# A decoder of four layers on one core: halving the exponentials of the 16-head attentions on GpSimd, inverting on VectorE, turning the inverses on TensorE

## The chip, the cores and the metric

One core of a Trainium2 chip runs the whole program in one launch. The metric is the program's device time in microseconds; lower is better.

## The reference

The program is a decoder with four layers of three parts (attention, cross attention, feed-forward), each followed by a layer norm over `x + part(x)`; x has 8 sequences of 128 tokens with 128 features. Three of the twelve parts contain the same kind of 16-head attention with head size 8, and the change touches those alone:

```python
# L1_xattn: mask over keys; L2_xattn: no mask; L2_ffn's first half: rotary positions, causal mask
scores = einsum('bhqd,bhkd->bhqk', q, k) / sqrt(8)
scores = where(mask, -1e15, scores)
attn   = softmax(scores, axis=-1)          # 8 sequences x 16 heads x 128 queries x 128 keys
ctx    = einsum('bhqk,bhkd->bhqd', attn, v)
out    = ctx.reshape(b, s, 128) @ Wo + bo
```

## The kernel before, in words

The program is written out by engine: TensorE (`pe`), ScalarE (`act`), VectorE (`dve`), GpSimd (`pool`) and SyncE each have one list of instructions in order, and semaphores hold the lists together. The order of the work is the order in which the functions are called in each list; nothing is planned by a cost. `wait("_x", n)` holds the engine's list until the semaphore of that name has counted n in this attention.

The three attentions are called `x1` (L1_xattn, with a mask for each sequence), `x2` (L2_xattn, no mask) and `f2` (L2_ffn, causal mask and rope). They run one after the other with other parts between them, by the same functions: `narrow_tensor` (line 546), `narrow_scalar` (659) and `narrow_vector` (706); f2 also uses `narrow_rope_vector` (686) and `narrow_rope_gpsimd` (699).

The work is in 16 waves: batch b (a sequence, 0 to 7) and half v (8 of the 16 heads), w = 2b + v. A wave takes these steps:

- TensorE, `scores` (lines 566 to 576): for x1 and f2 two matmuls that put the mask into PSUM (571), then four with 32 rows each (574); banks 2v and 2v+1.
- VectorE, `maxima` (709 to 717): the maximum of each head's 128 scores (712), then the subtraction from PSUM into `a_p[:, v]` in SBUF (716). The subtraction of wave w waits until wave w-2 has been transposed out of the same half of `a_p`.
- ScalarE, `exps` (667 to 669): the exponential in place, with the scale 8 ** -0.5.
- TensorE, `turn` (578 to 583): eight transpositions of 128x128 into banks 4 and 5.
- ScalarE, `copies` (671 to 674): banks 4 and 5 into `a_pt`.

When both halves of a batch are copied, TensorE does `weigh` (585 to 594), 16 matmuls with the values, and `total` (596 to 602), 16 matmuls with ones, which put the sum of each head's exponentials into PSUM in the transposed layout, eight rows for each head. VectorE's `outputs` (719 to 724) takes the reciprocal of the totals (721) and the product (723) into `a_oT`; the last step is the matmul with `wo` (636).

TensorE's list in loop b: scores of batch b+1, half 0, which wait for the subtraction of wave 2b; `weigh(b-1)`; `turn` of wave 2b; scores of batch b+1, half 1; `total(b-1)`; `turn` of wave 2b+1. ScalarE's list: exponential of wave w+1, then the copy of wave w. VectorE's: maxima and subtraction of wave 2b; `outputs(b-2)` and, in x1 alone, a piece of the rounding of the next part's weights (`four_bits`, 2146 to 2169); maxima and subtraction of wave 2b+1. GpSimd does nothing within the three attentions.

`link` (172) gives a VectorE instruction a semaphore and waits for it at once. `fill` (277) issues matmuls of zeros whose results nobody reads.

Of the kernel before, what the change touches and what calls it, by code (L numbers as in the profile page):

```python
# [91 lines left out]
def program(nc, xT_in, ctxT_in, ctx_in, mask_in, pack_in, sel8_in, count_in, empty_in, caus_in, identb_in,  # L92
# [5 lines left out]
    with ctx:  # L98
# [37 lines left out]
        raw_bo, bo = small[:, 56:60], small[:, 60:64]  # L136
        wsum = sb("wsum", [P, B])
# [25 lines left out]
        def bank(n):  # L163
            return ps[:, n, :]
# [164 lines left out]
        a_mx = A(12288, 2, NH // 2)  # L329
        a_rec = A(12304, 2, P)  # L330
        a_v = A(12672, B, NH, 4 * HD)
# [156 lines left out]

        CREDIT = {"a_pt": 1, "m_down": 1}

        def credited(eng, *names):
            for name in names:
# [7 lines left out]
                "a_pt": WAVES, "a_weighed": B, "a_rec": B, "a_oT": B, "a_rope_k": 0, "a_rope_q": 0,  # L500
# [45 lines left out]
        def narrow_tensor(pe, t, qsrc, rope, mask, wo, done="y_ready"):  # L546
# [56 lines left out]

            wait("_kb0", GH)
# [7 lines left out]
            for b in range(B):  # L612
                for v in range(2):
                    w = 2 * b + v
                    if b + 1 < B:
# [5 lines left out]
                        wait("_z", w + 1)  # L621
                        scores(b + 1, v)
# [3 lines left out]
                    if b > 0:  # L626
                        (total if v else weigh)(b - 1)
                    turn(v, w)
            weigh(B - 1)
# [29 lines left out]
        def narrow_scalar(act, t, rope, scale, bq=None):  # L659
# [17 lines left out]
            for b in range(B):  # L677
                for v in range(2):
# [3 lines left out]
                    copies(b, v, w)  # L682

        ROPED = ((4, 6), (2, 4))

        def narrow_rope_vector(dve, t, restore_x):

            wait = waits(dve, t)
            for p in range(2):
                for k, (proj, part) in enumerate((("_kproj", "_rope_k"), ("_qproj", "_rope_q"))):  # L690
                    wait(proj, p + 1)
                    for m, tab in enumerate(("cos", "sin")):
                        nc.vector.tensor_tensor(a_rope[:, k, m, p].rearrange("p (b t) -> p b t", b=HB),
                                                bank(ROPED[p][k] + m).rearrange("p (b t) -> p b t", b=HB),
                                                W(tab).unsqueeze(1).to_broadcast([P, HB, P]), ALU.mult).then_inc(R(t, part), 1)
# [10 lines left out]
        def narrow_vector(dve, t, meanwhile=None):  # L706
            wait = waits(dve, t)

            def maxima(v, w):
                wait("_scores", w + 1)  # L710
                sc = ps[:, 2 * v:2 * v + 2, :].rearrange("p a (g k) -> p (a g) k", g=4)
                nc.vector.tensor_reduce(a_mx[:, v], sc, AX.X, ALU.max).then_inc(R(t, "_mx"), 1)  # L712
                wait("_mx", w + 1)
                if w >= 2:
                    wait("_turned", w - 1)
                nc.vector.tensor_tensor(a_p[:, v], sc, a_mx[:, v].unsqueeze(2).to_broadcast([P, NH // 2, P]),  # L716
                                        ALU.subtract).then_inc(R(t, "_z"), 1)
# [1889 lines left out]
```

## Time and profile before

| what | value |
|---|---|
| median of 3 runs | 948.28 us |
| lowest and highest | 948.22 and 954.27 us |
| span of the profiled execution | 948.7 us |
| TensorE (matmul) busy in that execution | 882.5 us, 93% |
| VectorE, ScalarE, GpSimd busy | 670.6, 556.3, 182.2 us |

No other time is given for the profiled execution than its span. "Busy" counts an engine's instructions; a matmul's end is modelled. The views of the trace used below are: busy time by stretch, one line's instructions, the chain of waits (followed back from the last instruction), the order in time, and groups of instructions by line and form. Engines are PE = TensorE, PEld = its weight loads, DVE = VectorE, ACT = ScalarE, POOL = GpSimd.

### The profile page before, as it was taken

What the parts mean: (1) busy time and instruction counts of PE and PEld (TensorE: products, weight loads), DVE (VectorE), ACT (ScalarE), POOL (GpSimd) and SP (SyncE); (2) the same over time, 40 slices, a digit from 0 to 9 for tenths busy, and PEclk for the clock granted to TensorE, in tenths of its full rate; (3) what the DMA queues carried; (4) which work ended last, traced back from release to release, by engine and by line L of the source; (5) the groups of instructions that cost most, each with busy time, mean ns of one, the idle gap of its engine ahead of it and who ended that gap; (6) DMA issues with size and microseconds to landing.
All of it is one profiled execution on the core that took longest, in us unless ns stands there. A gap on an engine that the chain in (4) does not pass through costs nothing.

```text
span 948.7 us, 15321 instructions
## 1 busy us (share of the span) xinstructions
PE 882.5 (93%) x5199; PEld 572.2 (60%) x5219; DVE 670.6 (71%) x1123; ACT 556.3 (59%) x963; POOL 182.2 (19%) x157
## 2 busy tenths in 40 slices
PE   8999998999789888989899988999999999999997
PEld 4576645666535543445545554676446888888885
DVE  4566627777778849658858845542347999999996
ACT  5356624555655547366656541232476888888886
POOL 0111012332000000000020006335100443334430
PEclk9999999999999999999999999999999999999999
DMA  9000001111000000000000052401106999999982
GB/s 358 10 1 0 0 1 34 34 33 64 1 1 2 1 1 1 0 1 1 2 1 2 1 210 74 135 23 52 61 1 156 243 242 239 233 242 245 239 226 67
DMA packets 27746, 76.76 MB, mean 81 GB/s; under 512 B 4464, under 2 KB 10864, under 8 KB 27264
## 3 DMA queue, kind: packets, MB, share of 16 engines
q1 hardware_dynamic: 26448, 73.50, 28.2%
q0 software_dynamic: 1248, 2.57, 0.8%
q8 instruction: 34, 0.56, 0.3%
q14 instruction: 16, 0.13, 0.1%
HBM read 72.31 MB, written 5.27 MB: 82 GB/s over the span
## 4 chain that ended last, share of the span: by engine, by line
PE 69%; DVE 17%; ACT 9%; issue 3%; DMA 1%; SPq 0%; POOL 0%; DVEq 0%; another core or an unknown queue 0%; ACTq 0%; POOLq 0%
PE ps L743 9%; PE ps L745 9%; PE ps L744 9%; PE ps L1106 4%; PE ps L582 3%; PE ps L574 3%; PE ps L1122 2%; PE ps L599 2%; PE ps L593 2%; PE ps L280 2%; DVE arena L712 2%; PE ps L1386 2%; PE ps L217 2%; DVE arena L716 2%; DVE parts L777 2%
## 5 line engine op out<-in xcount | busy, mean ns | idle before, releaser
L743 PE MATMUL ps<-parts 128*128 128x512 f32 x416 | 169.0, 406 | 7.0 <-DVE parts L957 3.4
L745 PE MATMUL ps<-parts 128*128 128x512 f32 x416 | 162.3, 390 | 0.0
L744 PE MATMUL ps<-parts 128*128 128x512 f32 x416 | 162.2, 390 | 0.0
L773 ACT ACTIVATE parts<-ps 128x512 fp32r<-128x512 f32 x192 | 115.1, 600 | 61.2 <-PE ps L745 32.9
L777 DVE TENSOR_TENSOR parts<-ps,parts 128x512 fp32r<-128x512 f32 x192 | 132.5, 690 | 7.2 <-ACT parts L773 1.5
L2394 DVE TENSOR_TENSOR ps<-ps,arena 128x512 f32<-128x512 f32 x156 | 108.3, 694 | 3.6 <-DMA arena<-m_comb 2.5
L743 PEld LDWEIGHTS ps<-parts 128*128 128x128 f32 x416 | 78.2, 188 | 36.7 <-DVE parts L777 9.7
L1930 ACT ACTIVATE ps<-ps 128x512 f32<-128x512 f32 x156 | 90.8, 582 | 2.9 <-PE ps L745 0.4
L761 POOL TENSOR_TENSOR parts<-ring,zeros 128x1024 fp32r<-128x1024 f32 (+2 forms) x36 | 50.8, 1421 | 214.3 <-PE ps L745 177.3
L745 PEld LDWEIGHTS ps<-parts 128*128 128x128 f32 x416 | 78.1, 188 | 16.7
L744 PEld LDWEIGHTS ps<-parts 128*128 128x128 f32 x416 | 78.2, 188 | 15.2 <-issue 0.5
L669 ACT ACTIVATE arena<-arena 128x1024 f32<-128x1024 f32 x48 | 50.8, 1057 | 57.6 <-DVE arena L716 57.6
L280 PE MATMUL ps<-zeros 128*128 128x512 bf16 x279 | 68.8, 394 | 4.6 <-ACT arena L1848 1.9
L712 DVE TENSOR_REDUCE arena<-ps 128x8 f32<-128x1024 f32 x48 | 58.4, 1217 | 9.3 <-PE ps L574 9.1
L766 POOL TENSOR_TENSOR parts<-ring,parts 128x1024 fp32r<-128x1024 f32 (+2 forms) x36 | 63.9, 1785 | 2.2
L716 DVE TENSOR_TENSOR arena<-ps,arena 128x1024 f32<-128x1024 f32 x48 | 58.8, 1225 | 4.0 <-PE ps L582 2.4
L673 ACT ACTIVATE arena<-ps 128x1024 f32<-128x1024 f32 x48 | 48.7, 1015 | 16.0 <-PE ps L582 15.3
L582 PE MATMUL ps<-pack,arena 128*128 128x128 f32 x384 | 52.3, 279 | 4.0 <-ACT arena L673 4.0
L280 PEld LDWEIGHTS ps<-zeros 128*128 128x128 bf16 x294 | 28.6, 101 | 43.3 <-issue 14.7
L574 PE MATMUL ps<-arena 32*128 32x512 f32 x192 | 53.7, 639 | 1.0 <-DVE arena L716 0.9
L582 PEld LDWEIGHTS ps<-pack,arena 128*128 128x128 f32 x384 | 41.2, 141 | 17.2 <-issue 14.5
L1781 ACT ACTIVATE arena<-ps,arena 128x256 f32<-128x256 f32 x64 | 29.5, 474 | 28.2 <-DVE arena L2039 28.2
(447 smaller groups left out, 1402.0 us busy)
## 6 DMA issues: line engine op xcount, KB each, us to landing
arena<-m_comb SPq DMA_DIRECT2D x156, 256.0 KB, 5.6
ring<-m_in SPq DMA_DIRECT2D x20, 512.0 KB
arena<-m_in SPq DMA_DIRECT2D x4, 1408.0 KB
pack<-pack_in SPq DMA_DIRECT2D x1, 2058.5 KB, 10.2
ring<-m_up_in SPq DMA_DIRECT2D x8, 256.0 KB
slots_x<-empty_in SPq DMA_DIRECT2D x1, 1491.6 KB
pack<-pack_in SPq DMA_DIRECT2D x1, 1186.0 KB, 14.7
pack<-pack_in SPq DMA_DIRECT2D x1, 1149.5 KB, 12.3
```

What stands on the lines that cost most here:

```text
L280: nc.tensor.matmul(bank(spare), zeros[:, 0:P], zeros[:, :], start=True, stop=True, skip_group_check=True)
L574: ins = mm(bank(r), a_q[at, b * P:(b + 1) * P], a_kb[at, :, b * P:(b + 1) * P], start=mask is None, stop=True, skip_group_check=True, tile ...
L582: ins = nc.tensor.transpose(ps[:, 4 + n // 4, (n % 4) * P:(n % 4 + 1) * P], a_p[:, v, n, :], ident)
L712: nc.vector.tensor_reduce(a_mx[:, v], sc, AX.X, ALU.max).then_inc(R(t, "_mx"), 1)
L716: nc.vector.tensor_tensor(a_p[:, v], sc, a_mx[:, v].unsqueeze(2).to_broadcast([P, NH // 2, P]), ALU.subtract).then_inc(R(t, "_z"), 1)
L743: nc.tensor.matmul(dst, w_high, x_high, start=start, stop=False, skip_group_check=True)
L744: nc.tensor.matmul(dst, w_high, x_low, start=False, stop=False, skip_group_check=True)
L745: return nc.tensor.matmul(dst, w_low, x_high, start=False, stop=stop, skip_group_check=True)
L773: nc.scalar.activation(m_hh[0:rows, p], ps[0:rows, src, :], ACT.Copy).then_inc(R(t, "_hh"), 1)
L777: nc.vector.tensor_tensor(m_hl[0:rows, p], ps[0:rows, src, :], m_hh[0:rows, p], ALU.subtract).then_inc(R(t, "_hl"), 1)
L1930: A_(bank(2 + p) if sent else t_sg[:, p], bank(2 + p), ACT.Silu).then_inc(R("m3", "_silu"), 1)
L2394: V.tensor_tensor(bank(hidden_bank(j, p, lead)), bank(2 + p), half(t_c[:, slot], p), ALU.mult).then_inc(R("m3", "_hid"), 1)
```

## The change

The sums of the exponentials for batches 0 to 6 no longer come from TensorE's `total`. GpSimd adds the two halves of each head's 128 exponentials, then the halves of the result, and once more (128 to 64 to 32 to 16 elements for each head, three instructions a wave, `narrow_sums_gpsimd`). VectorE's new `inverse(b-1)`, at the end of loop b, sums the 16 that are left, inverts the 16 sums, and writes each of them eight times into `a_inv` (128 x 128). TensorE transposes `a_inv` after `turn` of wave 2b+1 (`turn_inverse`), ScalarE copies the result from PSUM (`spread_inverse`, at the end of its loop b), and VectorE's `outputs` for these batches waits for that copy and does the product alone. Batch 7 keeps `total` and VectorE's reciprocal.

Further: the subtraction waits for the halving of wave w-2 as well; it is now an addition of the negated maximum, and stays on VectorE. The scale 8 ** -0.5 moves from the exponential into q (a scaled bias made early in the program, or the rope products of q). Scores of batch b+1 wait for the exponential of wave w, too.

```diff
@@ narrow_tensor
+            def turn_inverse(b):
+                wait("_rec", b + 1)
+                nc.tensor.transpose(ps[:, 6 + b % 2, P:2 * P], a_inv[:, b % 2, :], ident).then_inc(R(t, "_weighed"), 1)
...
                         wait("_z", w + 1)
+                        wait("_p", w + 1)
                         scores(b + 1, v)
...
-                    if b > 0:
-                        (total if v else weigh)(b - 1)
+                    if b > 0 and v == 0:
+                        weigh(b - 1)
                     turn(v, w)
+                    if b > 0 and v == 1:
+                        turn_inverse(b - 1)
@@ narrow_scalar
-                    nc.scalar.activation(half(a_q, p), bank(2 + p), ACT.Identity, bias=bq).then_inc(R(t, "_q_ready"), 1)
+                    nc.scalar.activation(half(a_q, p), bank(2 + p), ACT.Identity, bias=bq, scale=SCALE8).then_inc(R(t, "_q_ready"), 1)
...
-                nc.scalar.activation(a_p[:, v], a_p[:, v], ACT.Exp, scale=scale).then_inc(R(t, "_p"), 1)
+                nc.scalar.activation(a_p[:, v], a_p[:, v], ACT.Exp).then_inc(R(t, "_p"), 1)
+
+            def spread_inverse(b):
+                wait("_weighed", b + 1)
+                nc.scalar.activation(a_rec[:, b % 2], ps[:, 6 + b % 2, P:2 * P], ACT.Copy).then_inc(R(t, "_spread"), 1)
...
             exps(0, 0)
             for b in range(B):
                 for v in range(2):
                     w = 2 * b + v
                     if w + 1 < WAVES:
                         exps(1 - v, w + 1)
                     copies(b, v, w)
+                if b > 0:
+                    spread_inverse(b - 1)
@@ narrow_vector
-                nc.vector.tensor_reduce(a_mx[:, v], sc, AX.X, ALU.max).then_inc(R(t, "_mx"), 1)
+                nc.vector.tensor_reduce(a_nmx[:, v], sc, AX.X, ALU.max, negate=True).then_inc(R(t, "_mx"), 1)
                 wait("_mx", w + 1)
                 if w >= 2:
                     wait("_turned", w - 1)
+                    wait("_added", 3 * w - 5)
...
+            def inverse(b):
+                wait("_added", 6 * b + 6)
+                wait("_p", 2 * b + 2)
+                link(nc.vector.tensor_reduce(a_sum[:, b % 2], a_eighth[:, b % 2], AX.X, ALU.add))
+                link(nc.vector.reciprocal(a_one, a_sum[:, b % 2].rearrange("p v m -> p (v m)")))
+                nc.vector.tensor_copy(a_inv[:, b % 2].rearrange("p (h d) -> p h d", d=HD),
+                                      a_one.unsqueeze(2).to_broadcast([P, NH, HD])).then_inc(R(t, "_rec"), 1)
...
             def outputs(b):
                 wait("_weighed", b + 1)
-                nc.vector.reciprocal(a_rec[:, b % 2], ps[:, 6 + b % 2, P:2 * P]).then_inc(R(t, "_rec"), 1)
-                wait("_rec", b + 1)
+                if b < B - 1:
+                    wait("_spread", b + 1)
+                else:
+                    nc.vector.reciprocal(a_rec[:, b % 2], ps[:, 6 + b % 2, P:2 * P]).then_inc(R(t, "_rec"), 1)
+                    wait("_rec", b + 1)
                 nc.vector.tensor_tensor(a_oT[:, b * P:(b + 1) * P], ps[:, 6 + b % 2, 0:P], a_rec[:, b % 2],
                                         ALU.mult).then_inc(R(t, "_oT"), 1)
...
                     maxima(v, 2 * b + v)
+                if b > 0:
+                    inverse(b - 1)
@@ new
+        def narrow_sums_gpsimd(pool, t):
+            wait = waits(pool, t)
+            for b in range(B - 1):
+                for v in range(2):
+                    w = 2 * b + v
+                    wait("_p", w + 1)
+                    nc.gpsimd.tensor_tensor(a_half, a_p[:, v, :, 0:64], a_p[:, v, :, 64:128], ALU.add).then_inc(R(t, "_added"), 1)
+                    wait("_added", 3 * w + 1)
+                    nc.gpsimd.tensor_tensor(a_quarter, a_half[:, :, 0:32], a_half[:, :, 32:64], ALU.add).then_inc(R(t, "_added"), 1)
+                    wait("_added", 3 * w + 2)
+                    if b >= 2:
+                        wait("_rec", b - 1)
+                    nc.gpsimd.tensor_tensor(a_eighth[:, b % 2, v], a_quarter[:, :, 0:16], a_quarter[:, :, 16:32], ALU.add).then_inc(R(t, "_added"), 1)
@@ vector, early in the program
+            V.tensor_scalar(scaled_bq[:, 0:1], W("x1_bq"), SCALE8, None, ALU.mult)
+            V.tensor_scalar(scaled_bq[:, 1:2], W("x2_bq"), SCALE8, None, ALU.mult)
```

In `narrow_rope_vector` the products become `scalar_tensor_tensor` with the constant 8 ** -0.5 for q and 1.0 for k. GpSimd's list gets `narrow_sums_gpsimd` of x1 behind its memset of the values' zeros, that of x2 behind the copies for L2_attn, and that of f2 behind `narrow_rope_gpsimd`.

## Rows read from the trace of the kernel before

**Rows 1.** The page's first line
```profile
span 948.7 us, 15321 instructions
```

**Rows 2.** Busy us by stretch (x1, x2, f2): PE, PEld, DVE, ACT, POOL, clock, DMA, GB/s
```profile
284.20:326.48 42.28, 39.96 (x534) 23.94 (x536) 38.06 (x43) 23.29 (x23) 0.00 (x0) 1.00 0.01 2
432.70:468.72 36.02, 34.63 (x500) 21.87 (x503) 33.40 (x35) 23.29 (x23) 0.00 (x0) 1.00 0.01 2
505.42:545.56 40.14, 39.03 (x522) 23.67 (x524) 33.41 (x34) 23.29 (x23) 0.00 (x0) 1.00 0.01 2
```

**Rows 3.** Line 716 in the same stretches: ns, first and last start us
```profile
L716 DVE TENSOR_TENSOR arena<-ps,arena x12: 1224/1225/1226, 284.2 to 326.5; 128x1024 f32<-128x1024 f32 x12
...
L716 DVE TENSOR_TENSOR arena<-ps,arena x12: 1224/1225/1225, 432.7 to 468.7; 128x1024 f32<-128x1024 f32 x12
...
L716 DVE TENSOR_TENSOR arena<-ps,arena x12: 1224/1224/1226, 505.4 to 545.6; 128x1024 f32<-128x1024 f32 x12
```

**Rows 4.** Chain that ended last, x2: start us, us, engine and line
```profile
440.96 1.04 PE ps L582 x8
...
442.02 1.03 ACT arena L673
...
443.10 1.08 PE ps L593 x32
444.18 1.02 PE ps L582 x8
445.21 1.06 PE ps L574 x4
446.26 1.01 PE ps L599 x32
```

**Rows 5.** The same view, f2
```profile
505.31 0.43 PE ps L571 x2
```

**Rows 6.** Order in time, x2: start us, us, engine, line, operation, idle before
```profile
441.03 0.96 DVE L721 RECIPROCAL arena<-ps 128x128 f32<-128x128 f32 x1 [0.25 <-PE ps L599]
...
442.02 0.29 DVE L723 TENSOR_TENSOR arena<-ps,arena 128x128 f32<-128x128 f32 x1
...
442.23 1.21 DVE L712 TENSOR_REDUCE arena<-ps 128x8 f32<-128x1024 f32 x1
...
443.48 1.23 DVE L716 TENSOR_TENSOR arena<-ps,arena 128x1024 f32<-128x1024 f32 x1
...
444.62 1.22 DVE L712 TENSOR_REDUCE arena<-ps 128x8 f32<-128x1024 f32 x1
444.74 1.06 ACT L669 ACTIVATE arena<-arena 128x1024 f32<-128x1024 f32 x1 [1.69 <-DVE arena L716]
...
445.70 1.01 ACT L673 ACTIVATE arena<-ps 128x1024 f32<-128x1024 f32 x1
```

**Rows 7.** Small VectorE operations: form, count, busy us, mean ns
```profile
L2117 DVE TENSOR_REDUCE arena<-arena 128x4 f32<-128x512 f32 x2 | 1.4, 686 | 0.1
...
L1219 DVE TENSOR_REDUCE arena<-arena 128x8 f32<-128x64 f32 x1 | 0.2, 220 | 0.0
...
L821 DVE RECIPROCAL arena<-arena 128x8 f32<-128x8 f32 x1 | 0.2, 203 | 0.0
...
L2067 DVE COPY small<-pack 128x1 f32<-128x1 f32 x1 | 0.1, 144 | 0.0
```

**Rows 8.** ScalarE from PSUM, 128x128
```profile
L1172 ACT ACTIVATE arena<-ps 128x128 f32<-128x128 f32 x23 | 6.4, 278 | 36.8 <-PE ps L1122 30.2 <-remote 3.5 <-issue 3.1
```

**Rows 9.** GpSimd additions
```profile
L766 POOL TENSOR_TENSOR parts<-ring,parts 128x256 fp32r<-128x256 f32 x8 | 5.9, 737 | 0.0
L704 POOL TENSOR_TENSOR arena<-arena 128x512 f32<-128x512 f32 x4 | 5.1, 1275 | 91.1 <-DVE arena L693 91.1
```

**Rows 10.** Columns as rows 2: 370 to 378 us, idle and lower clock
```profile
370.00:372.00 2.00, 0.34 (x2) 0.00 (x0) 2.00 (x1) 2.00 (x3) 0.00 (x0) 1.00 0.00 0
...
376.00:378.00 2.00, 1.78 (x6) 0.62 (x5) 2.00 (x3) 1.70 (x2) 0.00 (x0) 0.50 0.00 0
```

More of the change, by code:

```diff
@@ L136, in program @@
         raw_bo, bo = small[:, 56:60], small[:, 60:64]
+        scaled_bq = small[:, 6:8]
         wsum = sb("wsum", [P, B])
@@ L328, in program @@
         a_k = A(11264, T)
-        a_mx = A(12288, 2, NH // 2)
+        a_nmx = A(12288, 2, NH // 2)
         a_rec = A(12304, 2, P)
+        a_sum = A(12560, 2, 2, NH // 2)
+        a_inv = A(20352, 2, P)
+        a_one = A(12592, NH)
+        a_half = A(20864, NH // 2, HD * 8)
+        a_quarter = A(21376, NH // 2, HD * 4)
+        a_eighth = A(21632, 2, 2, NH // 2, HD * 2)
         a_v = A(12672, B, NH, 4 * HD)
@@ L485, in bankb @@
             return ps[:, n, :].bitcast(BF16)
+        SCALE8 = HD ** -0.5
         CREDIT = {"a_pt": 1, "m_down": 1}
@@ L657, in narrow_values_scalar, with narrow_scalar @@
             ins.then_inc(R(t, "_v_ready"), 1)
-        def narrow_scalar(act, t, rope, scale, bq=None):
+        def narrow_scalar(act, t, rope, bq=None):
             wait = waits(act, t)
@@ L692, in narrow_rope_vector @@
                     for m, tab in enumerate(("cos", "sin")):
-                        nc.vector.tensor_tensor(a_rope[:, k, m, p].rearrange("p (b t) -> p b t", b=HB),
-                                                bank(ROPED[p][k] + m).rearrange("p (b t) -> p b t", b=HB),
-                                                W(tab).unsqueeze(1).to_broadcast([P, HB, P]), ALU.mult).then_inc(R(t, part), 1)
+                        nc.vector.scalar_tensor_tensor(out=a_rope[:, k, m, p].rearrange("p (b t) -> p b t", b=HB),
+                                                       in0=bank(ROPED[p][k] + m).rearrange("p (b t) -> p b t", b=HB), scalar=SCALE8 if k else 1.0,
+                                                       in1=W(tab).unsqueeze(1).to_broadcast([P, HB, P]),
+                                                       op0=ALU.mult, op1=ALU.mult).then_inc(R(t, part), 1)
                     if p == 0:
@@ L704, in narrow_rope_gpsimd, with narrow_vector @@
                     nc.gpsimd.tensor_tensor(half(dst, p), a_rope[:, k, 0, p], a_rope[:, k, 1, p], ALU.add).then_inc(R(t, ready), 1)
-        def narrow_vector(dve, t, meanwhile=None):
+        def narrow_vector(dve, t, link, meanwhile=None):
             wait = waits(dve, t)
@@ L1274, in sorted_vector @@
                     diagonals()
-        SCALE8 = HD ** -0.5
         @block.sync
@@ L1842, in _ @@
             piece(act, "x1_bq")
-            narrow_scalar(act, "x1", False, SCALE8, W("x1_bq"))
+            narrow_scalar(act, "x1", False, scaled_bq[:, 0:1])
             folded_norm_scalar(act, 4, bo[:, 1:2])
@@ L1889, in _ @@
             piece(act, "x2_bq")
-            narrow_scalar(act, "x2", False, SCALE8, W("x2_bq"))
+            narrow_scalar(act, "x2", False, scaled_bq[:, 1:2])
             twin_norm_scalar(act, 7, "rms1", eps_rms, 1.0 + 1e-6, hsum, 2, bias=bo[:, 2:3])
@@ L1896, in _ @@
             narrow_spread_scalar(act, "f2", 1)
-            narrow_scalar(act, "f2", True, SCALE8)
+            narrow_scalar(act, "f2", True)
             act.wait_ge(S("f2_x2"), 2)
@@ L2169, in four_bits @@
                         V.tensor_tensor(W("l2_w" + part), W("l2_w" + part), r_now[:, k, :], ALU.subtract).then_inc(S("l2_folded"), 1)
-            narrow_vector(dve, "x1", four_bits)
+            narrow_vector(dve, "x1", link, four_bits)
             residual_norm_vector(dve, 4, bo[:, 1:2])
@@ L2309, in _ @@
             residual_norm_vector(dve, 6, meanwhile=scale_weights)
-            narrow_vector(dve, "x2")
+            narrow_vector(dve, "x2", link)
             for p in range(2):
@@ L2322, in _ @@
             narrow_rope_vector(dve, "f2", restore_x)
-            narrow_vector(dve, "f2")
+            narrow_vector(dve, "f2", link)
             wait_x(dve, 8)
@@ L2457, in _ @@
             G.memset(a_vflat, 0.0).then_inc(S("a_zeros"), 1)
+            narrow_sums_gpsimd(pool, "x1")
             wait_x(pool, 6)
@@ L2465, in _ @@
                               half(xT, p).rearrange("p (b t) -> p b t", b=HB)[:, :, 0:P - 1]).then_inc(S("l2_prev"), 1)
+            narrow_sums_gpsimd(pool, "x2")
             narrow_rope_gpsimd(pool, "f2")
+            narrow_sums_gpsimd(pool, "f2")
             sorted_gpsimd(pool)
```

6 lines of the change are left out of this document (3 added, 3 removed).

## The prediction

> **What bounds the kernel now.** The profiled execution spans 948.7 us [rows 1]. I read first the busy time by stretch, to see which engine has room in the three attention stages. Over the stretch of twelve waves that repeats itself in each stage (x1, x2, f2), TensorE is busy 39.96 of 42.28 us, 34.63 of 36.02 and 39.03 of 40.14; VectorE 38.06, 33.40 and 33.41; ScalarE 23.29 in each; GpSimd nothing [rows 2]. So TensorE is nearly full, VectorE stands close behind it (in x1 beside it), and GpSimd is free. The stretches are set by the subtraction of line 716: the fifth and the sixteenth of a stage begin at their ends [rows 3].
>
> The chain of waits of x2 shows one batch (two waves): transposes 1.04, ScalarE's copy 1.03, weighing 1.08, transposes 1.02, scores 1.06, totals 1.01: with small gaps 6.3 us, five of the six pieces TensorE's [rows 4]. f2 has a masking matmul pair of 0.43 before each scores [rows 5]. The totals are on the path: taking them away frees 1.01 us per batch of TensorE. The order in time of VectorE and ScalarE in x2 shows what comes right behind: reciprocal to product 0.99, product to maxima 0.21, maxima to subtraction 1.25, subtraction to maxima 1.14, so 0.99 + 0.21 + 1.25 + 1.14 + 1.25 + 1.14 = 5.98 of those 6.3 us [rows 6].
>
> **The change part by part.** Call a batch's waves 2b and 2b+1; an exponential, a copy and a transposition have the number of their wave.
>
> *TensorE.* It loses line 599's totals for seven of eight batches (1.01 us each) and gets one transposition, an eighth of the 1.02 us of eight [rows 4]: 0.13. Its work per batch becomes 6.3 - 1.0 + 0.1 = 5.4 us in x2 and 0.86 more, 6.3, in x1 and f2. Alone this would be worth 0.9 us a batch.
>
> *VectorE.* It loses the reciprocal of 128x128 (0.99 to the next start) and gets the function inverse: a reduction of 256 elements to 16, a reciprocal of 16 and a spread copy of 128. The reduction: 0.220 us at 64 elements and 0.686 at 512 [rows 7] give about 0.42 at 256. The reciprocal: between 0.203 at 8 elements [rows 7] and 0.958 us at 128 [rows 6]; some 0.25. The copy: between 0.144 at one element [rows 7] and the 0.29 of a 128x128 product [rows 6]; some 0.2, of which the last tenth runs beside the next instruction. With two waits on its own results I take 0.88 in all; bounds 0.6 and 1.1. So VectorE gains next to nothing: 0.99 out, 0.88 in. The subtraction becomes an addition of the negated maximum, same shape, cost nothing; leaving the scale out of the exponentials, nothing.
>
> The rows say that a wait on the own result costs: 1.25 us from maxima to subtraction with such a wait, 1.14 from subtraction to maxima without, for instructions of the same length [rows 6]. The Trainium skill, "VectorE: DVE Perf Modes", section "The DRAIN you can't avoid", says that a semaphore behind each VectorE operation costs nothing extra. By the rows the two waits in inverse cost 0.2 us a batch, by the page none; the page's sum would be 0.2 lower in each of fifteen periods, 3 us in all. The trace disagrees with the page here.
>
> *The new wait for ScalarE.* This part decides. For batches 0 to 6 the product in outputs(b-2) no longer waits for TensorE's totals but for ScalarE's spread_inverse(b-2). VectorE comes to it in loop b, right behind subtraction 2b. ScalarE is a queue in order: its loop b-1 ends with exponential 2b, copy 2b-1, spread_inverse(b-2). Exponential 2b can't start before subtraction 2b has ended. So whatever TensorE does, VectorE, having ended subtraction 2b, must wait for an exponential, a copy and the spread. Behind the waiting product stand in VectorE's queue the maxima and subtraction of wave 2b+1, inverse, and wave 2b+2; behind them all the rest. Before, the reciprocal in that place waited 0.25 us for the totals [rows 6].
>
> The period is now a closed chain, from the start of subtraction 2b to that of 2b+2:
> - subtraction to the start of the exponential: 1.26 (443.48 to 444.74) [rows 6]
> - exponential to copy on ScalarE: 0.96 (444.74 to 445.70) [rows 6]
> - copy to spread: 1.01 less the same overlap, 0.92 (the copy is in [rows 6])
> - spread of 128x128 from PSUM: 0.28 as line 1172 [rows 8], and 0.02 to VectorE: 0.30
> - product to maxima 0.21, maxima to subtraction 1.25, to the next 1.14, inverse 0.88, maxima to subtraction 1.25 [rows 6, 7]
> Sum 8.17 us, whichever mask the stage has. It is above TensorE's 5.4 or 6.3, so the relief of TensorE is worth nothing. It holds in every loop from b = 2 to b = 7.
>
> From the fifth to the sixteenth subtraction there are five periods and the half with the wait (1.26 + 0.96 + 0.92 + 0.30 + 0.21 + 1.25 = 4.90): 5 x 8.17 + 4.90 = 45.75 us.
> - x2: 36.02 before [rows 2], + 9.7
> - f2: 40.14 before, + 5.6
> - x1: VectorE also has the weight rounding there, 38.06 - 33.40 = 4.7 us [rows 2]; it stands behind the product, so it hides nothing: 50.5 against 42.28, + 8.2
> Sum + 23.5.
>
> *Scores wait for the exponential too.* In the first waves, where scores are just in time, each is held up to one exponential (1.06 us). Between 0 and 1.1 a stage; I take 0.3 in x2 and 0.7 in the two masked stages, where TensorE has less room: + 1.7. Behind a held scores on TensorE stand weighing and transpositions. Later it costs nothing: in 8.17 us the exponential is long there.
>
> *GpSimd's halving.* 512, 256 and 128 outputs a wave: 1.28 and 0.74 us for the first two [rows 9], some 0.45 for the last, 2.5 a wave and 5.0 a batch, with waits 5.2. Under 8.17, hence hidden. Subtraction w also waits for the halving of w-2, which ends some 1.3 us behind exponential w-2, two waves earlier.
>
> *The rest.* Two small VectorE operations early (0.15 us each, 0 to 0.3 together), the rope products with a constant scale (0), the last batch as before, the tail behind the sixteenth subtraction as before. I put 0.
>
> Total: 23.5 + 1.7 = 25.2 us. The profiled execution's 948.7 us [rows 1] become 973.9. The median of the runs shown is 948.28, 0.4 below, so I predict 973.5 us, slower by 2.7%.
>
> **The rivals.**
> *A, the clock falls as well (chance 0.12).* TensorE would stand idle a third of each period of x2, in pieces of one to two us. The trace has such a place: 370 to 372 with TensorE busy 0.34 of 2 us, and by 376 to 378 the granted clock is 0.50, the 1.2 GHz level [rows 10]. Against it: that idle time was longer in one piece. At half speed scores and transposition take 2 x (1.06 + 0.43 + 1.02) instead of 2.5 us between exponential 2b+1 and copy 2b+1, where there is room for some 0.5 to 1.0; each such period would lose 1 to 2 us. A third of 18 periods at 1.7: + 10, 984.
> *B, not slower (0.07).* If the spread inverse were there when VectorE comes, the period would lose what lies between the end of subtraction and product, 1.26 + 0.96 + 0.92 + 0.30 - 1.14 = 2.30, and be 5.87. Then the relief decides, over the 5.5 periods from the fifth subtraction to the sixteenth: x2 5.5 x 5.87 = 32.3 against 36.0, x1 4.7 more, 37.0 against 42.3, f2 bound by TensorE 5.5 x 6.3 = 34.7 against 40.1: - 3.7, - 5.3, - 5.4, and + 1.7 as above, - 12.7: 935.6. For it speaks only that TensorE is the fullest engine; it decides if exponential 2b is not in front of the spread in ScalarE's queue. The code puts it there, so I give it little.
> *C, GpSimd is the bound (0.05).* From 4.1 us a wave on, it holds up VectorE through the wait of line 716 or of inverse. That needs 1.6 times my 2.5. At 5.0 a wave, the period would be 10 and the time 1.8 x 16.5 = 30 us more, 1003. Its two rows lie on one line with their sizes, 0.74 at 256 and 1.28 at 512, so nothing near 1.6 is to be seen in them [rows 9]. The Trainium skill, "GPSIMD Engine Reference", section "Key points", says that GpSimd contends with VectorE only where VectorE has two SBUF inputs or a two-port mode; maxima and subtraction read PSUM, and by that rule too C has little chance.
>
> **How the numbers follow.** Forecast 0.76, A 0.12, B 0.07, C 0.05. The forecast's own width: inverse 0.6 to 1.1 over 17 periods, - 4.8 to + 3.7; the early waves - 1.7 to + 1.6; the spread 0.1 a period, 2: so 966 to 980. The range goes up into A: 965 to 986. A measurement of this kernel tells about 1% from no change. Faster by over 1% is B, 0.06; within 1% 0.03 (B in part, or half the wait hidden); slower 0.91.
>
> **What would show it.** In the profile after: the product (line 723 before) idle 2.2 to 2.4 us before it in six loops of each stage, released by ScalarE; subtractions 2b to 2b+2 8.2 us apart in x2 and in f2 alike, 8.5 to 9.6 in x1; TensorE's busy share in x2 down to two thirds; GpSimd 5 us a batch. The forecast is wrong if x2 and f2 keep different periods, if the product waits under 1 us, or if the subtraction waits for GpSimd.

## The result, and the profile of the changed kernel

The changed kernel takes 991.87 us (median of 4 runs, 987.8 to 997.4) against 948.25 for the kernel before: a ratio of 1.0403, 95% interval 1.0353 to 1.0452. The ratio is the measurement's own; dividing the two medians gives 1.046. The forecast was 973.5 us and 965 to 986. The direction and the new wait for ScalarE came as forecast; the time lies above the range, above all since the forecast has no term for the loss of TensorE's clock.

From the page of the changed kernel: its span, the busy times, and TensorE's busy share and granted clock in 40 slices.

```profile
span 995.6 us, 14324 instructions
...
PE 898.6 (90%) x4548; PEld 575.2 (58%) x4568; DVE 667.9 (67%) x1167; ACT 560.8 (56%) x984; POOL 287.0 (29%) x283
...
PE   8999898999787787989779778999898999999997
...
PEclk9999999999997799996889989999999999999999
```

The span is 46.9 us longer than that of [rows 1]. The profiled execution is the slowest of the four, so what is read from it is at the upper end. The clock row is lower in the slices of x1 and x2, and in one slice at the end of f2. Where the time went is best seen in three stretches, each from the start of an attention's first subtraction to the start of its matmul with `wo` (busy us of TensorE, its weight loads, VectorE, ScalarE, GpSimd; then the granted clock, DMA share, GB/s):

```profile
272.70:352.30 79.60, 63.87 (x518) 36.17 (x518) 52.25 (x71) 33.81 (x39) 36.45 (x42) 0.83 0.00 1
440.52:515.80 75.28, 60.93 (x487) 36.74 (x486) 45.69 (x61) 33.59 (x39) 34.27 (x42) 0.75 0.00 1
532.74:598.50 65.76, 52.73 (x513) 30.21 (x512) 44.45 (x59) 34.08 (x41) 34.24 (x42) 0.95 0.00 1
```

In the kernel before, the same stretches were:

```profile
272.36:335.70 63.34, 57.21 (x734) 34.30 (x734) 52.74 (x57) 32.42 (x32) 0.00 (x0) 1.00 0.01 1
422.33:478.00 55.67, 50.40 (x704) 31.99 (x703) 46.55 (x47) 32.41 (x32) 0.00 (x0) 1.00 0.01 1
494.96:553.00 58.04, 54.73 (x731) 33.62 (x730) 45.37 (x45) 33.17 (x34) 0.00 (x0) 1.00 0.01 2
```

So the attentions grew by 16.3, 19.6 and 7.7 us, 43.6 together; 3.3 us lie outside of them. TensorE is busy 60.93 us in x2, although 7 of 8 totals are gone (50.40 before): its instructions got longer, at a mean clock of 0.75.

The list of waits has a new entry that the kernel before had not: VectorE's product (now line 760) waits for ScalarE's spread (line 690). The numbers are us in all, how often, and the longest.

```profile
DVE arena L760 <- ACT arena L690: 57.7, 21, 3.9
```

The order in time in x2, at full clock, shows the wait as the forecast had it. Columns as in [rows 6]:

```profile
482.29 1.23 DVE L741 TENSOR_TENSOR arena<-ps,arena 128x1024 f32<-128x1024 f32 x1
...
483.47 0.27 PE L615 MATMUL ps<-pack,arena 128*128 128x128 f32 x1
483.55 1.06 ACT L685 ACTIVATE arena<-arena 128x1024 f32<-128x1024 f32 x1 [1.30 <-DVE arena L741]
...
484.51 1.01 ACT L694 ACTIVATE arena<-ps 128x1024 f32<-128x1024 f32 x1
...
485.42 0.27 ACT L690 ACTIVATE arena<-ps 128x128 f32<-128x128 f32 x1
485.79 0.29 DVE L760 TENSOR_TENSOR arena<-ps,arena 128x128 f32<-128x128 f32 x1 [2.27 <-ACT arena L690]
...
486.00 1.22 DVE L736 TENSOR_REDUCE arena<-ps 128x8 f32<-128x1024 f32 x1
```

Subtraction 2b starts at 482.29 and ends at 483.52. The transposed inverse is in PSUM by 483.74 (line 615). But ScalarE's next instruction is the exponential of that same subtraction (483.55), then the copy (484.51), then the spread (485.42); the product comes at 485.79 after 2.27 us of idleness. From one such product to the next are 8.22 us in x2 and in f2 alike where the clock is full (8.17 forecast).

### The profile page after: what moved, and what is told of

Same layout as the page of the kernel before. It is cut to its first block, busy times and chain, and to the rows that moved or that the text cites. A ratio compares the mean times of both kernels' runs of the same rounds, so it can differ in the third digit from the quotient of the medians.

```text
span 995.6 us, 14324 instructions
## 1 busy us (share of the span) xinstructions
PE 898.6 (90%) x4548; PEld 575.2 (58%) x4568; DVE 667.9 (67%) x1167; ACT 560.8 (56%) x984; POOL 287.0 (29%) x283
## 4 chain that ended last, share of the span: by engine, by line
PE 62%; DVE 20%; ACT 10%; issue 4%; DMA 3%; POOL 1%; SPq 0%; DVEq 0%; another core or an unknown queue 0%; ACTq 0%; POOLq 0%
PE ps L797 8%; PE ps L799 7%; PE ps L798 7%; PE ps L1160 4%; PE ps L582 3%; DVE arena L736 3%; PE ps L590 3%; DVE arena L741 3%; DMA arena<-m_comb 2%; ACT arena L685 2%; PE ps L1176 2%; PE ps L281 2%; PE ps L601 2%; PE ps L1438 2%; PE ps L218 2%
## 5 line engine op out<-in xcount | busy, mean ns | idle before, releaser
L784 POOL TENSOR_TENSOR arena<-arena 128x512 f32<-128x512 f32 x42 | 53.2, 1267 | 129.3 <-ACT arena L685 129.3
L582 PE MATMUL ps<-arena 32*128 32x512 f32 x192 | 63.3, 743 | 9.1 <-ACT arena L685 9.1
L590 PEld LDWEIGHTS ps<-pack,arena 128*128 128x128 f32 x384 | 49.6, 161 | 35.8 <-issue 35.6
L590 PE MATMUL ps<-pack,arena 128*128 128x128 f32 x384 | 62.5, 315 | 7.7 <-ACT arena L694 7.5
L736 DVE TENSOR_REDUCE arena<-ps 128x8 f32<-128x1024 f32 x48 | 58.5, 1218 | 11.6 <-PE ps L582 11.4
## 6 DMA issues: line engine op xcount, KB each, us to landing
arena<-m_in SPq DMA_DIRECT2D x4, 1408.0 KB, 10.6
```

The source lines that it names most:

```text
L582: ins = mm(bank(r), a_q[at, b * P:(b + 1) * P], a_kb[at, :, b * P:(b + 1) * P], start=mask is None, stop=True, skip_group_check=True, tile ...
L590: ins = nc.tensor.transpose(ps[:, 4 + n // 4, (n % 4) * P:(n % 4 + 1) * P], a_p[:, v, n, :], ident)
L736: nc.vector.tensor_reduce(a_nmx[:, v], sc, AX.X, ALU.max, negate=True).then_inc(R(t, "_mx"), 1)
```

## The experiments

I held that two things happen (theory S): the product stands behind an exponential and a copy in ScalarE's queue, and the idle time that this makes lets TensorE's clock fall. Rivals: GpSimd's additions (G), and the new wait of scores for the exponential (P). "Period" is the time from one batch to the next, and an "end" is the time from a stage's sixteenth subtraction to its matmul with `wo`. The kernels below are named by what they change. "Attentions" is the sum of the three stretches defined above, from each kernel's one profiled run, so its scatter is not known; the kernel before has 177.1 us, the changed one 220.6.

| kernel | median us | ratio to before, interval | attentions us | clock x1, x2, f2 |
|---|---|---|---|---|
| changed kernel | 991.87 | 1.040 (1.035 to 1.045) | 220.6 | 0.83 0.75 0.95 |
| wait alone, in the kernel before | 1010.89 | 1.061 (1.055 to 1.067) | 237.8 | 0.84 0.88 0.87 |
| spread first | 980.22 | 1.030 (1.023 to 1.037) | 206.4 | 0.95 0.81 0.92 |
| product late | 945.45 | 0.9935 (0.991 to 0.996) | 170.5 | 1.00 0.91 1.00 |
| zeros ahead of scores | 993.09 | 1.042 (1.037 to 1.048) | 216.2 | 0.96 0.95 0.97 |
| scores don't wait for the exponential | 984.78 | 1.034 (1.028 to 1.040) | 210.5 | 0.82 0.87 0.92 |
| the same, zeros at the ends | 981.48 | 1.031 (1.024 to 1.038) | 204.0 | 0.91 0.90 1.00 |
| scores don't wait, more GpSimd | 986.22 | 1.035 (1.026 to 1.043) | 214.6 | 0.84 0.85 0.85 |
| product late, scores don't wait, more GpSimd | 958.57 | 1.005 (1.002 to 1.009) | 185.1 | 0.97 0.89 0.92 |
| product late, scores don't wait | 944.98 | 0.9909 (0.987 to 0.994) | 165.8 | 1.00 1.00 0.97 |
| the same, zeros at the ends | 944.85 | 0.9888 (0.985 to 0.992) | 164.3 | 1.00 1.00 1.00 |
| product late, in the kernel before | 953.35 | 0.9995 (0.996 to 1.003) | 173.6 | 1.00 1.00 1.00 |

The kernel before, measured anew beside each group of kernels, scattered between 947.5 and 961.6 us (medians of 950.5, 955.6 and 956.0), so the ratios are to be compared and not the medians.

**The wait alone.** The kernel before, with VectorE's outputs held until the copy that stands where the spread would:

```diff
             def outputs(b):
                 wait("_weighed", b + 1)
+                if b < B - 1:
+                    wait("_pt", 2 * b + 4)
```

> The kernel before with one edit: VectorE's outputs(b), for b of 0 to 6, also waits for ScalarE's copy of wave 2b+3, which is where the spread inverse stands in the changed kernel. No GpSimd, no inverse, TensorE keeps its totals. Theory S: the closed chain is 1.26 + 0.96 + 1.07 + 0.99 + 0.21 + 1.25 + 1.14 + 1.25 = 8.1 us a batch in x2 and f2 (x1 above 9), against 6.3 and 7.0, so + 32 us at full clock, 970 to 985 us, TensorE keeping more of its work and so more of its clock. Rivals G and P: no change from 948, as none of their parts is in it.

Measured 1010.89 us, 1.061: slower than the whole change, with nothing of GpSimd, the inverse or the new wait of scores in it. The order in time in x2 shows the same wait (exponential, copy, then reciprocal and product):

```profile
457.95 1.06 ACT L669 ACTIVATE arena<-arena 128x1024 f32<-128x1024 f32 x1 [0.30 <-DVE arena L716]
...
459.71 1.02 ACT L673 ACTIVATE arena<-ps 128x1024 f32<-128x1024 f32 x1 [0.70 <-PE ps L582]
...
460.84 0.96 DVE L723 RECIPROCAL arena<-ps 128x128 f32<-128x128 f32 x1 [2.92 <-ACT arena L673]
...
461.83 0.29 DVE L725 TENSOR_TENSOR arena<-ps,arena 128x128 f32<-128x128 f32 x1
```

Two batches of x2 ran at 0.99 of full clock, with periods of 8.16 and 8.17 us (8.1 expected). The time is above the expected 970 to 985. TensorE still has the totals here, and the clock fell too: at 0.82 and 0.83 batches of x2 took 9.4 and 9.6 us, those of f2 10.2 at 0.83 against 8.6 at full clock, and those of x1 up to 12.4 at 0.77. Rivals G and P said no change; neither is needed for a cost of this size.

**Spread first.** The changed kernel, with only ScalarE's order changed:

```diff
                     w = 2 * b + v
+                    if b > 0 and v == 1:
+                        spread_inverse(b - 1)
                     if w + 1 < WAVES:
                         exps(1 - v, w + 1)
                     copies(b, v, w)
-                if b > 0:
-                    spread_inverse(b - 1)
```

> The changed kernel with one edit in ScalarE's list: the spread of batch b-1 ahead of exponential 2b+2 and copy 2b+1 instead of behind both; VectorE's product stays where the change has it. Theory S (it is the place in ScalarE's queue that costs): the product then waits only for the transposed inverse, some 0.4 us, in place of 2.3; exponential 2b+2 waits a little for the spread. Worked out with the same durations: periods 6.9 us in x2 and 7.7 in f2, the three attentions 14 us shorter than in the changed kernel at full clock and the clock higher too: 960, plus or minus 6. If the inverse itself comes late (GpSimd, VectorE's inverse or TensorE's transposition), the wait and the period of 8.2 us stay, and so does 985 to 995.

Measured 980.22 us. The order in time in f2:

```profile
552.25 1.09 PE L590 MATMUL ps<-pack,arena 128*128 128x128 f32 x8
...
553.18 0.27 PE L615 MATMUL ps<-pack,arena 128*128 128x128 f32 x1
553.49 0.28 ACT L690 ACTIVATE arena<-ps 128x128 f32<-128x128 f32 x1 [1.59 <-PE ps L615]
553.66 1.05 ACT L685 ACTIVATE arena<-arena 128x1024 f32<-128x1024 f32 x1
553.87 0.29 DVE L760 TENSOR_TENSOR arena<-ps,arena 128x128 f32<-128x128 f32 x1 [1.70 <-ACT arena L690]
```

The exponential now stands behind the spread. The product still waits, 1.70 us in f2: the transposition (line 615) comes behind scores and eight transpositions. I had expected 0.4, too little; the period nevertheless came out as worked out, 7.71 us in f2 (7.7) and 6.95 in x2 where the clock was full (6.9). The place in the queue is worth 0.5 us a batch in f2 and 1.3 in x2. The total missed the expected 960 by 20 us. The attentions took 206.4 us where the sum had about 188: x2 lost time at a mean clock of 0.81 (one batch took 11.4 us at 0.50), and the ends took 11.0, 11.4 and 11.4 us against 9.2, 9.3 and 7.4 before.

**Product late.** The changed kernel, with VectorE's order changed instead:

```diff
                     if v == 1:
-                        if b >= 2:
-                            outputs(b - 2)
                         if meanwhile:
                             meanwhile(b)
                     maxima(v, 2 * b + v)
+                if b >= 2:
+                    outputs(b - 2)
                 if b > 0:
                     inverse(b - 1)
```

> The changed kernel with one edit: VectorE does the product of batch b-2 behind the second subtraction of loop b instead of ahead of it. Theory S (the product stands behind an exponential and a copy in ScalarE's queue, and TensorE's clock falls because of the idle time that this makes): when VectorE comes to the product 2.4 us later, the spread inverse has landed, so the wait of 2.3 us goes, the period in x2 becomes 8.2 - 2.3 = 5.9 us and in f2 6.2, TensorE has nearly no idle time, the clock stays at 1.00, and the time is 948 - 12 = 936 us, faster than the kernel before. Rival G (GpSimd's additions hold the waves up or slow VectorE down): the waves still follow at 8 us and the time stays above 985. Rival P (the new wait of scores for the exponential is the cost): the time stays above 980 too, since that wait is kept.

Measured 945.45 us, 0.9935 (0.991 to 0.996): faster than both kernels, by little against the kernel before. Periods of 5.86 us in x2 and 6.26 in f2 (5.9 and 6.2 expected). It missed 936. The early waves of x2 still lost their clock; and x1 began 3.5 us later than in the kernel before, of which more below. Busy time by stretch in x2 (TensorE, loads, VectorE, ScalarE, GpSimd, clock):

```profile
423.00:426.00 3.00, 1.14 (x5) 0.33 (x4) 2.97 (x3) 1.06 (x1) 1.11 (x1) 1.00 0.00 0
...
430.00:437.00 7.00, 7.00 (x51) 4.38 (x49) 3.85 (x6) 2.08 (x2) 4.94 (x7) 0.50 0.00 0
```

TensorE is busy 1.14 of 3 us, waiting for the exponential, and four us later the clock is 0.50 for seven us; the fifth subtraction came 14.7 us behind the first (10.4 before).

**Scores without the wait for the exponential.** One line less in the changed kernel:

```diff
                         wait("_z", w + 1)
-                        wait("_p", w + 1)
                         scores(b + 1, v)
```

> The changed kernel without the wait of scores for the exponential. Theory S: in the steady loops scores start 1.1 us earlier but nothing waits for them, so the period stays 8.2 us where the clock is full; in the first waves it saves 0.3 to 0.7 us a stage and the idle 1.9 us ahead of the fourth scores of x2, behind which the clock fell first; the clock can still fall in the steady loops, so 975 to 992. Rival P (this wait is the main cost): the time comes back to within 5 us of 948.

Measured 984.78 us. The period stays 8.22 us in x2 and f2, as S says, and the fifth subtraction of x2 comes 10.9 us behind the first where the changed kernel took 15.8. As the main cost P falls. It isn't free, though: the attentions are 10 us shorter in the profiled runs, while the intervals of the two ratios overlap. How the wait costs more than its own delay shows in x1: a batch at a clock of 0.53 took 10.4 us in the changed kernel, and the same batch at 0.52 took 9.3, as at full clock, in the version with zeros at the ends (below), which has no such wait. So the wait and the half clock act together, and these runs don't part them fully.

**Zeros ahead of scores.** The changed kernel with matmuls that nobody reads:

```diff
                         wait("_z", w + 1)
+                        fill(2 if mask is not None and v == 0 else 4, 2 * v)
                         wait("_p", w + 1)
```

> The changed kernel with matmuls of zeros on TensorE ahead of each scores, in the bank that scores is about to write, between its wait for the subtraction and its wait for the exponential (four, or two in the first half of the masked stages). Nothing else moves. It parts the two costs. Theory S: the wait of the product for ScalarE stays at 2.3 us and the period at 8.2 us in x2 and f2, but the granted clock stays at 1.00 in x1 and x2, and the time is the 973 us of the forecast, plus or minus 4. If the clock were only a symptom (the stages are as long without it), the time would stay at 988 to 997. Rivals G and P: no change from 992 either, since neither is touched.

Measured 993.09 us: a miss, and within the 988 to 997 that I had set down for a clock that is only a symptom. The clock in the three stretches did rise to 0.96, 0.95 and 0.97, the period stayed 8.22, and the attentions took 216.2 us, 4.4 less than in the changed kernel. They did not come to the 202 of full clock: the ends still took 11.9, 11.9 and 9.1 us against 9.2, 9.3 and 7.4 before. Outside of the attentions the profiled run took 3 us more than the changed kernel's, ahead of x1 and between x1 and x2. So a matmul of zeros in the loops alone buys nothing that the time shows, and that the clock costs time rests on the profiles.

**Zeros at the ends.** On top of the version whose scores don't wait:

```diff
+                    if w == WAVES - 1:
+                        wait("_z", w)
+                        fill(9, 0)
                     turn(v, w)
...
+            fill(4, 0)
             weigh(B - 1)
```

> The changed kernel without the wait of scores for the exponential, and with nine matmuls of zeros ahead of the last transpositions of each attention and four ahead of the last weighing, into bank 0. Theory S with the clock: in the run without that wait, x2 and f2 kept full clock in the loops and a period of 8.22, but the ends (sixteenth subtraction to the matmul with wo) took 11.8, 10.5 and 9.1 us against 9.2, 9.3 and 7.4 of the kernel before, with TensorE's instructions at twice their length. With the fills the ends come back to within 0.5 us of those, and the time is 977, about 6 under the run without. If the ends are long for another reason (the last inverse, the last spread), they stay and the time stays at 983.

Measured 981.48 us (the profiled execution spans 978.1). The ends came back to 9.3, 9.8 and 7.4 us. Busy time by stretch:

```profile
271.40:344.40 73.00, 60.95 (x530) 34.21 (x531) 52.00 (x71) 33.27 (x39) 37.20 (x42) 0.91 0.00 1
434.06:500.80 66.74, 53.03 (x499) 32.30 (x499) 45.93 (x61) 33.01 (x39) 34.23 (x42) 0.90 0.00 1
517.76:582.10 64.34, 53.18 (x525) 29.48 (x525) 44.69 (x59) 33.67 (x41) 34.26 (x42) 1.00 0.01 1
```

The mean clock is still 0.91 and 0.90 in x1 and x2, but nearly every batch has the length that it has at full clock, so I take this as the design's price at full clock, less the wait of scores: 204.0 us, 27.0 more than the kernel before, where my sum without that wait had 23.5. Of the 43.6 us in the profiled run of the change, 16.6 are left. Some 2 are the wait of scores by itself: first to fifth subtraction took 12.6 us against 12.1 in x1 and 11.7 against 10.9 in f2, both at full clock, and in x2 11.5 (with the zeros ahead of scores) against 10.9. The other 14 to 15 are what the clock took, in part by way of that wait. They are split among the early waves (above all of x2), the loops (above all of x1) and the ends. This is one profiled run against another: in the ratios the two kernels are 1.040 and 1.031, about 9 us apart, with overlapping intervals. The fills alone bring 3.3 us in the median, also with overlapping intervals.

**More GpSimd.** One more addition of 256 outputs a wave, into memory that nobody reads, in two versions:

```diff
+                    nc.gpsimd.tensor_tensor(spare_q[:, :, :], a_half[:, :, 0:32], a_half[:, :, 32:64], ALU.add).then_inc(S("extra"), 1)
+                    pool.wait_ge(S("extra"), extra[0])
                     nc.gpsimd.tensor_tensor(a_quarter, a_half[:, :, 0:32], a_half[:, :, 32:64], ALU.add)
```

> The changed kernel without the wait of scores for the exponential, plus one more GpSimd addition of 256 outputs a wave into memory nobody reads, so 3.4 us a wave instead of 2.6. Theory S: GpSimd has 4.1 us a wave, so the period stays 8.22 us in x2 and f2 and the time at that of the run without, 981 to 987. Rival G (GpSimd holds the waves up): each batch gets 1.6 us longer, 9.8 us, 1010.

> The same extra GpSimd addition in the version with the late product and without the wait of scores for the exponential. There a wave takes 2.9 us in x2, less than the 3.4 of GpSimd: now GpSimd is the bound, the period goes to 6.8 us in x2 and f2 and the time to 940 + 12 = 952. If GpSimd works beside the rest without ever being waited for, it stays 5.9 and 6.2.

Behind early product: 986.22 us (two runs), periods 8.22 in the steady loops of x2 and f2; GpSimd has room there. Behind late product: 958.57 us, 1.005 (952 expected; the ends took 11.3, 15.0 and 11.3 us), and periods of 6.75 us in both (6.8 expected), GpSimd without a pause:

```profile
448.47 1.26 POOL L785 TENSOR_TENSOR arena<-arena 128x512 f32<-128x512 f32 x1
449.81 0.72 POOL L788 TENSOR_TENSOR spare_q<-arena 128x256 f32<-128x256 f32 x1
450.62 0.73 POOL L790 TENSOR_TENSOR arena<-arena 128x256 f32<-128x256 f32 x1
451.43 0.46 POOL L794 TENSOR_TENSOR arena<-arena 128x128 f32<-128x128 f32 x1
451.84 1.28 POOL L785 TENSOR_TENSOR arena<-arena 128x512 f32<-128x512 f32 x1
```

A wave's four additions take 3.37 us, half of 6.75. So G is a real bound, with the period worked out; the changed kernel doesn't reach it.

**Product late, scores without the wait; then with zeros at the ends.** Both edits in the changed kernel, then four zeros ahead of the last transpositions and four ahead of the last weighing.

> The changed kernel with both edits: the product behind the second subtraction, and scores without the wait for the exponential. Theory S: periods 5.9 us in x2 and 6.2 in f2 as with the late product alone, and now the first waves of x2 too (fifth subtraction 10.4 to 10.9 us behind the first, where the late product alone took 14.7 at a falling clock): 940 us, plus or minus 3, the fastest so far. If the wait for the exponential is free, as my forecast had it for all but the first waves, the time is that of the late product alone, 945.

> The version with the late product and without the wait of scores for the exponential, plus four matmuls of zeros ahead of the last transpositions of each attention and four ahead of its last weighing. Its profiled run had an end of 9.7 us in f2 (sixteenth subtraction to the matmul with wo) against 7.4 of the kernel before, with TensorE's instructions at twice their length. With the fills: ends as before, 942 us, 2 to 3 under the run without. If the median stays at 945, the clock's losses lie elsewhere in the program.

Measured 944.98 us, 0.9909 (0.987 to 0.994), and 944.85 us, 0.9888 (0.985 to 0.992). Both are about 1% faster than the kernel before. The one can't be told from the other or for sure from the late product alone. So the expected 940 and 942 were missed, and the gain of leaving out the wait of scores shows in the profile alone: the fifth subtraction of x2 came 10.9 us behind the first, as expected, where the late product alone took 14.7. The zeros shortened one end, that of f2, from 9.7 to 8.2 us. Busy time by stretch in the last:

```profile
275.83:335.00 59.17, 52.89 (x524) 30.06 (x525) 52.39 (x71) 33.23 (x39) 34.70 (x42) 1.00 0.01 1
423.50:476.50 53.00, 45.98 (x493) 27.79 (x493) 45.62 (x61) 33.57 (x39) 34.08 (x42) 1.00 0.01 1
493.51:545.60 52.09, 50.11 (x521) 29.44 (x521) 45.09 (x59) 34.70 (x41) 34.16 (x42) 1.00 0.01 1
```

164.3 us, 12.8 less than before. TensorE is busy 50.11 of 52.09 us in f2. In x2, over the eleven waves from the fifth subtraction to the sixteenth, VectorE is busy 31.20 of 32.07 us and TensorE 28.60, so there VectorE is the bound. Yet this profiled run spans 946.5 us, only 2.2 less than the kernel before, since it took 10.6 us more outside of the attentions.

**Product late in the kernel before.** The same move of `outputs` without any other part of the change.

> The kernel before with one edit: the reciprocal and the product of batch b-2 behind the second subtraction of loop b. It tells what the late place alone is worth, without GpSimd's sums. x2 and f2 are bound by TensorE at 6.3 and 7.0 us a batch, so no change there; in x1 the 0.4 to 0.6 us that VectorE waits for the totals in six loops go: - 3 us, 945 to 947 where the kernel before takes 948. If the gain of the late-product versions came from the place alone, it would be as fast as they are.

Measured 953.35 us, 0.9995 (0.996 to 1.003): no difference that can be told, although its attentions are 3.5 us shorter in the profiled run. The late place alone is not the gain; with the new sums it is what lets them pay.

**Outside of the attentions.** This last kernel has the same instructions ahead of x1 as the kernel before, yet x1 began at 275.4 us and not at 272.4. Busy time by stretch ahead of x1, in the kernel before and in this one:

```profile
200.00:272.00 72.00, 63.98 (x269) 39.45 (x272) 50.91 (x87) 41.09 (x73) 11.82 (x11) 1.00 0.08 27
...
200.00:272.00 72.00, 64.38 (x260) 41.02 (x261) 50.26 (x87) 40.24 (x72) 12.08 (x11) 0.95 0.08 27
```

The clock is 1.00 in the one and 0.95 in the other. In the thirteen profiled runs x1 began at 271.4 to 273.0 us nine times and at 275.4 to 276.3 four times. What lies outside of the attentions took 770 to 782 us in all. So a difference of a few us between two profiled runs says nothing of the edit unless it lies in the stage that was edited.

## Why the prediction was wrong, point by point

The step that failed is the clock: the sum has no term for it, and rival A, which has one, was given a small chance and too small a price. The other steps first, in the order of the prediction.

- **VectorE and its inverse: right.** Start to start in x2 of the changed kernel, subtraction, reduction, reciprocal, copy, maxima:

```profile
461.55 1.22 DVE L741 TENSOR_TENSOR arena<-ps,arena 128x1024 f32<-128x1024 f32 x1
462.69 0.41 DVE L748 TENSOR_REDUCE arena<-arena 128x16 f32<-128x256 f32 x1
...
463.13 0.25 DVE L749 RECIPROCAL arena<-arena 128x16 f32<-128x16 f32 x1
463.42 0.23 DVE L750 COPY arena<-arena 128x128 f32<-128x128 f32 x1
463.56 1.22 DVE L736 TENSOR_REDUCE arena<-ps 128x8 f32<-128x1024 f32 x1
```

 From 462.69 to 463.56 are 0.87 us; I took 0.88. The measured parts are 0.41, 0.25 and 0.23 us. With own waits the next instruction starts 0.03 to 0.04 us behind the end; without, the maxima start 0.09 ahead of the copy's end. So the waits cost some 0.1 us each, as [rows 6] had it. The Trainium skill's "VectorE: DVE Perf Modes", section "The DRAIN you can't avoid", has nothing extra for a semaphore behind each of eight equal copies; for these forms the measurement differs. The same section also says that an operation that isn't held starts earlier, which fits the maxima here.
- **The new wait for ScalarE: right.** 2.27 us idle and 8.22 us a batch, where the closed chain gave 2.30 and 8.17. None of the three signs of being wrong came: x2 and f2 had the same period, the product waited over 2 us, and the subtraction never waited for GpSimd. The wrong number came from something that the signs did not ask after. From the fifth to the sixteenth subtraction x2 took 46.1 us and x1 52.0 in the version whose scores don't wait (45.75 and 50.5 forecast), f2 46.7 in the changed kernel itself. With the lost clock the changed kernel took 47.4 and 55.1 in x2 and x1, and two products of x1 waited 3.8 and 3.9 us. What the forecast put at 0 came to little: first to fifth subtraction 0.2 to 0.5 us a stage, without the wait of scores.
- **GpSimd's halving: right.** 1.26, 0.73 and 0.46 us, 2.6 us a wave with the waits; I took 2.5 and 2.6:

```profile
481.42 1.26 POOL L784 TENSOR_TENSOR arena<-arena 128x512 f32<-128x512 f32 x1 [2.35 <-ACT arena L685]
...
482.76 0.73 POOL L786 TENSOR_TENSOR arena<-arena 128x256 f32<-128x256 f32 x1
...
483.57 0.46 POOL L790 TENSOR_TENSOR arena<-arena 128x128 f32<-128x128 f32 x1
```

- **Scores wait for the exponential: the delay right, its effect on the clock left out.** I took 0.3 us in x2 and 0.7 in x1 and f2, by the length of the exponential. At full clock it was 0.5 in x1 and 0.8 in f2. But in x2 the fifth subtraction came 5.4 us later than in the kernel before. Busy time by stretch at that place (clock behind the fifth busy time):

```profile
440.00:442.00 2.00, 1.12 (x5) 0.29 (x3) 1.97 (x3) 0.22 (x1) 0.00 (x0) 1.00 0.00 0
442.00:444.00 2.00, 1.02 (x4) 0.33 (x4) 1.97 (x2) 0.84 (x1) 1.08 (x1) 0.86 0.00 0
444.00:446.00 2.00, 2.00 (x9) 1.41 (x8) 1.36 (x2) 1.06 (x1) 1.84 (x4) 0.50 0.00 0
```

 TensorE is busy 1.12 and 1.02 of 2 us, then the clock is 0.50, the 1.2 GHz level, up to the fifth subtraction at 456.3. In the version whose scores don't wait, these waves ran at 1.00. I had priced the delay, and not what the idle time does to the clock.
- **Rival A, the clock: the step that failed.** I gave it 0.12 and 10 us, and the argument against it was that the idle time of [rows 10] was longer in one piece (TensorE busy 0.34 of 2 us). Shorter pieces came before a fall too: 1.80 and 1.00 us in x2, in some batches and not in others. TensorE's busy share at full clock was the two thirds that I had forecast, 5.42 of 8.20 us. The next batch lost the clock:

```profile
481.20:489.40 8.20, 5.42 (x57) 3.29 (x57) 5.79 (x9) 4.09 (x6) 4.91 (x6) 1.00 0.00 1
489.40:497.60 8.20, 7.48 (x53) 4.39 (x54) 5.79 (x9) 4.08 (x6) 4.90 (x6) 0.61 0.01 2
```

 It was no longer for that: both periods are 8.22 us, because TensorE had room. So rival A's price, 1 to 2 us lost in each such period, holds in part only: a batch of x2 at 0.50 throughout took 9.3 us, and three of x1 took 10.5, 10.1 and 10.4 where the version with zeros at the ends took 9.0, 9.5 and 9.3. The ends, which I had set at 0, took 2.7 us more in x1 and 2.8 in x2. In all the clock cost 14 to 15 us in the profiled run, in part by way of the wait of scores. With rival A's 10 us the forecast would have been 983.5 us, still 8 short of the median. The rest of the difference to my sum in that run is 3.7 us in the other terms (1.2 of it x1's loop) and 3.3 outside of the attentions. Why the clock falls in one batch and not in the next stays open.
- **Rival B: its sum was met, in part by luck.** 12.7 us against 12.8 measured in the attentions, in a kernel that takes the spread off the path by its place in the code. But from the fifth to the sixteenth subtraction x1 gained 4.6 us, x2 4.0 and f2 7.1, where B had 5.3, 3.7 and 5.4. B also counted 1.7 against the gain for a wait of scores that this kernel hasn't. The early waves (1.1 us longer) and the ends (1.8 longer), which B had at nothing, made up for it.

## What to carry to other kernels

Ahead of handing a small step to another engine, read what stands in front of it in that engine's queue: here 0.27 us of work arrived 2.3 us late, since two 1 us instructions for the next wave stood before it, one of which depended on the waiting engine itself. Moving the consumer one wave later turned 4.0% slower into 0.65% faster. When a change makes TensorE wait where it was full before, work out what the stage takes with TensorE's work at half clock, in the first waves, in the loops and at the ends. Where TensorE has room it may cost nothing (8.22 us at 0.61 as at 1.00); where its work is on the path it does (9.7 us at 0.50 for a batch of x2's first waves that takes 6.1 at full clock without the wait of scores).

## What the runs showed of the hardware

- The clock falls behind pieces of idle time that I had thought harmless: with TensorE busy 1.12 of 2 us, and 1.14 of 3, it was at 0.50 a few us later. In x2 the same loop ran with 1.8 and 1.0 us of idle time for two batches at full clock, then lost it. That a second execution of the same program loses it elsewhere would fit the scatter of the times, but no program was profiled twice, so it isn't shown.
- A batch's length need not follow the clock: 8.22 us at 1.00 and at 0.61 in x2.
- GpSimd and VectorE do get in each other's way in one form. In x1, where the weight rounding runs beside the halving (order in time):

```profile
318.11 1.84 DVE L2215 TENSOR_TENSOR arena<-arena 128x1152 f32<-128x1152 f32 x1
...
318.81 1.45 POOL L790 TENSOR_TENSOR arena<-arena 128x128 f32<-128x128 f32 x1
```

 This VectorE instruction with two SBUF inputs took 1.84 us against 1.35 in the kernel before, and GpSimd's addition of 128 outputs 1.45 us against 0.46. Another GpSimd addition, of 256 outputs, took 1.91 us against 0.73 at 297.86, beside VectorE's other instruction of that form, which kept its 1.35. Maxima and subtractions, which read PSUM, kept their 1.22 us. That agrees with the Trainium skill's "GPSIMD Engine Reference", section "Key points". It cost VectorE 0.5 us in x1; for GpSimd's delays nothing waited.
